# Two chained per-batch weight products: all 64 batches written out on TensorE and VectorE, the combined weight made from two picks

## The diff under test

TensorE's and VectorE's loops are gone: all 64 batches are written out, and their waits are for constants. I is added to both tables in place (to W1's as before, in another table then, and now to W0's too); a batch has two picks in place of three, and its two indices lie side by side and are loaded together. VectorE subtracts I from the product and does it between the two halves of the batch before. The wait for the weight product is left out on VectorE but for the first, since TensorE has made it ahead of the half that VectorE waited for. The wait count of the two halves is split into two semaphores.

```diff
-            def pick(b, k):
-                pool.wait_ge(m_done, b + 1)
-                i = pool.value_load(idx_sb[0:1, bass.ds(b, 1)], min_val=0, max_val=S0 - 1)
-                j = pool.value_load(idx_sb[0:1, bass.ds(b + (BATCH + 1), 1)], min_val=0, max_val=S1 - 1)
...
-                nc.gpsimd.tensor_copy(aT[:, k, :], at).then_inc(picked, 1)
-                nc.gpsimd.tensor_copy(bi[:, k, :], b1i).then_inc(picked, 1)
-                nc.gpsimd.tensor_copy(bw[:, k, :], b1).then_inc(picked, 1)
+            def pick(row, k, name):
...
+                pool.wait_ge(m_done, row)
+                pool.reg_load([subject_reg, condition_reg],
+                              idx_sb[0:1, bass.ds(row, 1), :].rearrange("p b r -> p (b r)"))
...
+                nc.gpsimd.tensor_copy(aT[:, k, :], w0T_sb[:, bass.ds(subject, 1), :].rearrange("c a d -> c (a d)"))
+                nc.gpsimd.tensor_copy(bi[:, k, :], w1_sb[:, bass.ds(condition, 1), :]
+                                      .rearrange("c a d -> c (a d)")).then_inc(picked, 1)
...
+            with pool.Fori(1, BATCH + 1, 2) as row:
                 for k in range(2):
-                    pick(u * 2 + k, k)
-            pick(BATCH, 0)
+                    pick(row + k, k, f"turn{k}")
+            pick(BATCH + 1, 0, "behind")
...
+            product_ab(0).then_inc(ab_first, 1)
+            for b in range(BATCH):
+                s = b % SLOTS
+                product_ab(b + 1)
+                if b % GROUP == 0:
+                    pe.wait_ge(x_in[s // GROUP], 16 * (b // SLOTS + 1))
                 for h in range(2):
+                    if h == 0:
+                        pe.wait_ge(m_done, b + 3)
+                    elif b > 0:
+                        pe.wait_ge(half1_added, b)
                     for n in range(2):
                         col = h * HALF + n * BANK
-                        last = nc.tensor.matmul(ps_x[:, h, n * BANK:(n + 1) * BANK], m[:, s % 2, :],
+                        last = nc.tensor.matmul(ps_x[:, h, n * BANK:(n + 1) * BANK], m[:, b % 2, :],
                                                 xs[:, s, col:col + BANK], start=True, stop=True)
-                    last.then_inc(half_done, 1)
+                    last.then_inc(half0_done if h == 0 else half1_done, 1)
...
-            with pe.Fori(0, TURNS) as t:
-                for n in range(SLOTS):
...
+            def make_m(b):
+                nc.vector.tensor_tensor(m[:, b % 2, :], ps_ab[:, b % 2, 0:C], ident[:, :],
+                                        ALU.subtract).then_inc(m_done, 1)
...
+            add_ident(w1_sb, S1).then_inc(w1_ident, 1)
+            dve.wait_ge(w0_in, 16)
+            add_ident(w0T_sb, S0).then_inc(w0_ident, 1)
+            dve.wait_ge(ab_first, 1)
+            make_m(0)
+            for b in range(BATCH):
+                add_half(b, 0)
+                make_m(b + 1)
+                add_half(b, 1).then_inc(half1_added, 1)
```

More of the change, by code:

```diff
@@ L31, in cond_resid_kernel @@
     SLOTS = GROUPS * GROUP
-    TURNS = NGROUPS // GROUPS
-    assert C == 128 and HALF == 2 * BANK and NGROUPS == 1 + TURNS * GROUPS
+    assert C == 128 and HALF == 2 * BANK
     ctx = ExitStack()
@@ L44, in cond_resid_kernel @@
         w1_sb = sb("w1_sb", [C, S1, C])
-        w1i_sb = sb("w1i_sb", [C, S1, C])
         w0T_sb = sb("w0T_sb", [C, S0, C])
-        idx_sb = sb("idx_sb", [1, 2 * (BATCH + 1)], idx.dtype)
+        idx_sb = sb("idx_sb", [1, BATCH + 2, 2], idx.dtype)
         ident = sb("ident", [C, C])
@@ L50, in cond_resid_kernel @@
         bi = sb("bi", [C, 2, C])
-        bw = sb("bw", [C, 2, C])
         m = sb("m", [C, 2, C])
@@ L64, in cond_resid_kernel @@
         ident_done = sem("ident_done")
-        w1i_done = sem("w1i_done")
+        w1_ident = sem("w1_ident")
+        w0_ident = sem("w0_ident")
         picked = sem("picked")
-        ab_done = sem("ab_done")
+        ab_first = sem("ab_first")
         m_done = sem("m_done")
-        half_done = sem("half_done")
-        half_added = sem("half_added")
+        half0_done = sem("half0_done")
+        half1_done = sem("half1_done")
+        half1_added = sem("half1_added")
         def slots_of(s):
@@ L109, in _ @@
             pool.wait_ge(idx_in, 16)
[L110 to L113, removed]
+            pool.wait_ge(w1_ident, 1)
+            pool.wait_ge(w0_ident, 1)
+            with pool.Fori(1, BATCH + 1, 2) as row:
                 for k in range(2):
-                    pick(u * 2 + k, k)
-            pick(BATCH, 0)
+                    pick(row + k, k, f"turn{k}")
+            pick(BATCH + 1, 0, "behind")
@@ L118, in _, with product_ab @@
         @block.tensor
         def _(pe):
[L120 to L129, removed]
+            def product_ab(b):
+                pe.wait_ge(picked, b + 1)
+                return nc.tensor.matmul(ps_ab[:, b % 2, 0:C], aT[:, b % 2, :], bi[:, b % 2, :],
+                                        start=True, stop=True)
@@ L130, in product_x @@
+            product_ab(0).then_inc(ab_first, 1)
[4 more added lines that the diff above has]
+                    pe.wait_ge(x_in[s // GROUP], 16 * (b // SLOTS + 1))
                 for h in range(2):
-                    pe.wait_ge(half_added, b * 2 + (h + 1))
+                    if h == 0:
+                        pe.wait_ge(m_done, b + 3)
+                    elif b > 0:
+                        pe.wait_ge(half1_added, b)
@@ L133, in product_x @@
                     for n in range(2):
                         col = h * HALF + n * BANK
-                        last = nc.tensor.matmul(ps_x[:, h, n * BANK:(n + 1) * BANK], m[:, s % 2, :],
+                        last = nc.tensor.matmul(ps_x[:, h, n * BANK:(n + 1) * BANK], m[:, b % 2, :],
                                                 xs[:, s, col:col + BANK], start=True, stop=True)
-                    last.then_inc(half_done, 1)
-            pe.sem_inc(half_done, 2)
-            product_ab(0, 0)
@@ L141, in _ @@
-            for s in range(GROUP):
-                product_ab(s + 1, s + 1)
-                product_x(s, s, 1)
-            with pe.Fori(0, TURNS) as t:
-                for n in range(SLOTS):
[L146 to L150, removed]
+                    last.then_inc(half0_done if h == 0 else half1_done, 1)
         @block.vector
@@ L157, in _ @@
             dve.wait_ge(w1_in, 16)
[L158 to L184, removed]
+            add_ident(w1_sb, S1).then_inc(w1_ident, 1)
[7 more added lines that the diff above has]
+                add_half(b, 1).then_inc(half1_added, 1)
         @block.scalar
         def _(act):
-            act.dma_start(idx_sb[:, :], idx.rearrange("r n -> (r n)").rearrange("(a n) -> a n", a=1)).then_inc(idx_in, 16)
+            act.dma_start(idx_sb[:, :, :].rearrange("a n r -> a (n r)"),
+                          idx.rearrange("n r -> (n r)").rearrange("(a n) -> a n", a=1)).then_inc(idx_in, 16)
             for g in range(NGROUPS - 1):
                 s = g % GROUPS
-                act.wait_ge(half_added, (g + 1) * 2 * GROUP + 2)
+                act.wait_ge(half1_added, (g + 1) * GROUP)
                 act.dma_start(out[g, :, :], slots_of(s)).then_inc(x_out[s], 16)
@@ L195, in _ @@
                 b = BATCH - GROUP + n
-                act.wait_ge(half_added, 2 * b + 4)
+                act.wait_ge(half1_added, b + 1)
                 act.dma_start(out[NGROUPS - 1, :, n * T:(n + 1) * T],
@@ L213 @@
                                   .reshape(B // group, C, group * T)),
-        "idx": np.pad(np.stack([np.asarray(itok_B_0_30), np.asarray(itok_B_0_15)]), ((0, 0), (0, 1))),
+        "idx": np.pad(np.stack([np.asarray(itok_B_0_30), np.asarray(itok_B_0_15)], axis=1), ((1, 1), (0, 0))),
         "w": np.ascontiguousarray(np.concatenate([np.asarray(L1_cond_weights).transpose(1, 0, 2),
```

15 lines of the change are left out of this document (11 added, 4 removed).

## The computation

```python
def reference(x, itok_B_0_30, itok_B_0_15, L0_cond_weights, L1_cond_weights):
    ...
    x = x + _L0_cond_ref(x, itok_B_0_30, L0_cond_weights)   # einsum('bct,bcd->bdt', x, weights[subjects])
    x = x + _L1_cond_ref(x, itok_B_0_15, L1_cond_weights)   # the same with weights[condition]
    return x
```

## The kernel as it stood

| | |
|---|---|
| time, median of 3 (lowest to highest) | 327.0 us (326.79 to 327.22) |
| the profiled execution: time, span | 327.22 us, 325.2 us |
| PE busy, share of span | 255.1 us, 78% |
| DVE busy, share of span | 172.0 us, 53% |
| POOL busy, share of span | 50.4 us, 16% |
| DMA moved | 137.41 MB, mean 423 GB/s |
| HBM read, written | 70.26 MB, 67.11 MB |
| DMA share of time and rate, 0 to 20 us | 0.95, 393 GB/s |
| DMA share of time and rate, 50 to 100 us | 1.00, 430 GB/s |
| DMA share of time and rate, 250 to 300 us | 1.01, 435 GB/s |
| DMA share of time and rate, 312 to 325.2 us | 0.68, 288 GB/s |
| chain that ended last | DMA 52%, PE 38%, issue 2%, DVE 1%, POOLq 1% |

### Its profile

One profiled execution on the slowest core, in us unless ns is written; L12 is line 12 of the kernel. 1 busy time (PEld: TensorE's weight loads), 2 busy tenths in 40 slices (PEclk: granted clock), 3 DMA queues, 4 the chain that ended last, 5 costly groups with the idle time before them and its releaser, 6 DMA issues.

```text
span 325.2 us, 3049 instructions
## 1 busy us (share of the span) xinstructions
PE 255.1 (78%) x642; PEld 119.2 (37%) x642; DVE 172.0 (53%) x194; POOL 50.4 (16%) x202
## 2 busy tenths in 40 slices
PE   0149999999999779795997949879694997949900
PEld 0124444444444334342443424334242443414400
DVE  2006777767677616575375735727475275734610
POOL 0110111212221101202011110101111011110000
PEclk9999999999999959998699998979999599977975
DMA  7999999999999999999999999999999999999994
GB/s 306 464 399 443 451 387 443 401 440 443 427 423 437 447 415 427 451 435 411 443 443 423 427 443 439 411 439 451 415 427 447 435 411 443 447 419 423 447 402 207
DMA packets 5333, 137.41 MB, mean 423 GB/s; under 512 B 593, under 2 KB 594, under 8 KB 594
## 3 DMA queue, kind: packets, MB, share of 16 engines
q1 hardware_dynamic: 2592, 70.26, 50.5%
q10 hardware_dynamic: 2738, 67.11, 47.9%
HBM read 70.26 MB, written 67.11 MB: 422 GB/s over the span
## 4 chain that ended last, share of the span: by engine, by line
DMA 52%; PE 38%; issue 2%; DVE 1%; POOLq 1%; POOL 0%; SPq 0%
PE ps_x L135 36%; DMA out<-xs 30%; DMA xs<-x 20%; DMA w0T_sb<-w 3%; PE ps_ab L123 2%; DVE xs L173 1%; POOLq L100 0%; POOLq L101 0%; POOL bw L107 0%; SPq L79 0%; DVE m L166 0%; POOL aT L105 0%; POOLq L113 0%; POOL bi L106 0%; POOLq L106 0%
## 5 line engine op out<-in xcount | busy, mean ns | idle before, releaser
L135 PE MATMUL ps_x<-xs,m 128*128 128x512 f32 x512 | 248.1, 630 | 39.1 <-DMA xs<-x 34.6
L173 DVE TENSOR_TENSOR xs<-ps_x,xs 128x1024 f32<-128x1024 f32 x128 | 156.7, 1224 | 124.4 <-PE ps_x L135 124.4
L135 PEld LDWEIGHTS ps_x<-xs,m 128*128 128x128 f32 x512 | 98.4, 203 | 143.2 <-issue 126.6
L105 POOL COPY aT<-w0T_sb 128x128 f32 x65 | 19.1, 293 | 250.6 <-issue 250.6
L123 PEld LDWEIGHTS ps_ab<-bi,aT 128*128 128x128 f32 x130 | 24.9, 194 | 45.3 <-issue 30.7
L123 PE MATMUL ps_ab<-bi,aT 128*128 128x128 f32 x130 | 25.8, 281 | 14.3 <-POOL bw L107 14.3
L166 DVE TENSOR_TENSOR m<-ps_ab,bw 128x128 f32<-128x128 f32 x65 | 18.3, 281 | 7.5 <-PE ps_ab L123 7.5
L107 POOL COPY bw<-w_sb 128x128 f32 x65 | 19.1, 293 | 0.0
L106 POOL COPY bi<-w1i_sb 128x128 f32 x65 | 19.1, 293 | 0.0
L158 DVE TENSOR_TENSOR w1i_sb<-w_sb,ident 128x2048 f32<-128x2048 f32 x1 | 2.3, 2292 | 5.8 <-DMA w_sb<-w 5.8
L94 POOL TENSOR_SCALAR_AFFINE_SELECT ident<-ident 128x128 f32<-128x128 f32 x1 | 0.3, 292 | 0.2 <-POOL ident L92 0.2
## 6 DMA issues: line engine op xcount, KB each, us to landing
xs<-x SPq DMA_DIRECT2D x16, 4096.0 KB, 32.0
out<-xs ACTq DMA_DIRECT2D x15, 4096.0 KB, 46.2
out<-xs ACTq DMA_DIRECT2D x4, 1024.0 KB, 15.4
w0T_sb<-w SPq DMA_DIRECT2D x1, 2048.0 KB, 9.4
w_sb<-w SPq DMA_DIRECT2D x1, 1024.0 KB, 5.0
idx_sb<-idx ACTq DMA_DIRECT2D x1, 0.5 KB
```

The source lines that it names most:

```text
L105: nc.gpsimd.tensor_copy(aT[:, k, :], at).then_inc(picked, 1)
L135: last = nc.tensor.matmul(ps_x[:, h, n * BANK:(n + 1) * BANK], m[:, s % 2, :], xs[:, s, col:col + BANK], start=True, stop=True)
L173: nc.vector.tensor_tensor(xh, ps_x[:, h, :], xh, ALU.add).then_inc(half_added, 1)
```

## Measured

About level: a run takes 0.48% less time than it did.

| | before | after |
|---|---|---|
| time, median of 6 (lowest to highest) | 327.11 us (326.79 to 327.28) | 325.38 us (325.30 to 326.01) |
| ratio after / before, 95% interval | | 0.9952 (0.9939 to 0.9965) |
| the profiled execution: time, span | 327.22 us, 325.2 us | 325.32 us, 323.6 us |
| DMA moved, mean rate | 137.41 MB, 423 GB/s | 137.46 MB, 425 GB/s |
| last store issued, last store landed | 309.8 us, 324.7 us | 307.3 us, 323.1 us |

In the later runs some executions, of the kernel before too, took 328 to 332 us in place of about 327, so medians of the lowest runs of each kernel are given beside the ratios and intervals, which take in more of them.

What follows compares the result with a forecast made beforehand. The prediction took the DMA transfers to bound the kernel, 137.41 MB at 423 GB/s being the whole span; with start and middle covered, 327.0 + 0 gave 327.0 us, range 325.9 to 328.8 us.

Steps and rivals of the forecast that it cites:

- the transfers bound the kernel: Whole span: DMA engines full in every slice but first and last, 137.41 MB at 423 GB/s; compute savings lie under transfers.
- I's addition to W0's table fits ahead of x: At the start: 4.6 us more before the first pick, second weight product ending about 20 us, x's products from 20.45 us.
- M comes just in time and a batch keeps its 3.66 us: Mid-kernel: M there at 103.90 us, TensorE's next weight product from 103.92 us, so the batch time should hold.
- the sum, 327.0 + 0 us: Whole kernel: bytes and order of loads and stores unchanged, so 0 us change, giving 327.0 us.
- The way to a slower end: Near a group's end: longer code fetched through full DMA engines stalls an engine, delaying store and reload; 329.5 us, slower 0.20.

## Review

### Why the prediction missed

It forecast 327.0 us, no change, in a range from 325.9 us; the kernel took 325.4 us (ratio 0.9952, 0.9939 to 0.9965).

- That the transfers bound the kernel, and no compute does, held. With a needless VectorE addition of 1.22 us in each batch of the last group the changed kernel issued its last store 3 us later and in the traced execution took 325.51 us all the same. The four lowest of ten such runs took 325.5 to 326.0 us; the other six took 327.3 us and more, and no trace of those tells why.
- That I's addition to W0's table fits ahead of x held: it took 4.43 us (4.6 had been worked out), the first copy began at 16.17 us (17.2), the second weight product ended at 18.51 us (about 20), and x was waited for until 20.23 us.
- That M comes just in time and a batch keeps its 3.66 us held: M was there at 298.40 us, TensorE took it at 298.71 us. What did change is the last group. Before the change it began at the lower of the clock's two levels (granted 0.50 from 292 to 296 us, 1.2 GHz, after TensorE had idled for 4.65 us), and its first batch took 5.87 us; after the change TensorE had idled for 1.60 us, the granted clock was 1.00, and the batch took 3.70 us. That brought the last store forward by 2.56 us, and as the run with the needless additions shows, it gave next to nothing.
- The step that failed is the sum, 327.0 + 0 us because every byte stays as it was. It took the 16 DMA engines for one engine that is full to the end, and the bytes over the mean rate for a time that can't change. Fixed bytes gave a fixed time. The mean hides the tail: the page's last slice stood at 4 tenths, and behind 322 us one engine worked alone. The span ends with the engine that is last, and that term was in no part of the sum. Measured as the 16th landing of the last store less the 8th, it is 3.6 us before (324.71 and 321.07 us) and 2.1 us after (323.10 and 321.03); the 15th landings are at 322.46 and 322.63 us.
- The way to a slower end, that the longer code is fetched through the full DMA engines, named real traffic with the wrong effect. No compute engine's standstill set the end; the fetch costs time on the DMA engine that it falls on, and by the sums below that engine was not the last. TensorE's code packets went from two to five, and the kernel got faster.

The main cause of the measured 1.7 us: the last of the 16 DMA engines ends 1.61 us earlier (324.71 to 323.10 us), while the eighth ends where it did (321.07 and 321.03 us), and the span is shorter by 1.60 us. That engine is late by data packets of 32 KB that are slow by 10 to 100 ns each: behind 50 us they add up to 3.5 us before the change and 1.8 us after, against 3.6 and 2.1 us by which its last landing is behind the eighth. The slow store packets never begin less than a packet's length apart, as those of a single engine would. By this account the code packets, about 1.35 us each with the packet behind, held up other engines: they fit the fifteenth landing, 1.4 and 1.6 us behind the eighth.

Two runs without any compute show this. The same transfers alone had no slow packet behind 50 us and took 323.89 us, with all 16 landings within 0.7 us. With nothing added but 1500 semaphore increments on TensorE, which fetch six code packets of 16 KB, they took 325.91 us, with 1.9 us of slow packets and the last engine 2.0 us behind the eighth. That such code brings slow packets is shown; that its fetching brings them is not. They began at 35.9 us, behind the first hundred increments, and the first code packet came at 55.3 us. No run has the increments without the fetch, or the fetch without them.

Each part of the change gave some of it, by the lowest runs: with the loops alone written out 326.6 us, with two picks and M between the halves alone 326.4 us, beside 327.1. The intervals over all runs of these two allow for no gain at all. Earlier stores are not the reason: the first had its last store 1.7 us earlier than before the change, the second 1.5 us later, and the slow store packets fell to 2.4 and 2.5 us. Why this arrangement leaves fewer of them stays open. Half a code packet's worth of increments at the head of TensorE's code, which moved its code packets from 58.0 and 101.5 us to 42.6 and 75.0 us in the kernel before, changed nothing (327.3 us).

By the Trainium skill, Runtime: NRT & Kernel Launch, section "Instruction fetch mechanics", code is fetched in blocks of 16 KiB, 256 instructions, by a DMA queue of the sequencer, and the crossing of a block is mostly hidden. TensorE's packets agree: 16384 bytes each, and 1500 increments brought six. On another queue (q14 of the page) they came in 8 KB: 1440 increments on ScalarE brought eleven. Hidden the fetch was from TensorE, whose batches began at 56.40, 60.06 and 63.72 us with a code packet at 58.0 us, but not from the DMA engine that carried it.

### What to carry to other kernels

Where the DMA engines are full throughout, read the last slices and the spread of the 16 landings of the last store before putting the end down to bytes over rate: between the transfers alone and this kernel lay 3.3 us, nearly all of it one engine's delay. In such a kernel a compute schedule moved by microseconds may be worth nothing, while instructions that do no work can cost a per cent or more (1440 idle increments on ScalarE, 0.1 MB of code: 5.1 us). A change of half a per cent there is no proof of the reason for which it was made.

### What the runs showed of the hardware that was not expected

- One 16 KB code packet takes 0.88 to 0.96 us of one DMA engine (once 1.59 us), where a 32 KB data packet takes 1.21 us, and most often 0.39 to 0.46 us more on the packet behind it.
- An engine that is late stays late while the DMA engines are full. In the kernel before, the last landing of every transfer from 56 us to the end came 1.5 us or more behind the eighth (the landings don't name the engine). The first of these, at 57.57 us, came ahead of the first code packet (58.0 us), so not all of such a spread is from code.
- Store packets slow by 21 to 32 ns on average come in a series over the whole kernel (104 of 1872 before the change, 74 after, none in the transfers alone), spaced as one engine's would be, and with idle TensorE instructions and no compute at all too. Their sum, loads counted in, is most of the last engine's delay: 3.5 of 3.6 us before the change, 1.8 of 2.1 us after.
